# The last leaky step of a four-layer graph network: three engines in turn, or two VectorE passes by halves

**Trace summary.** One profiled execution on the slowest core, in us unless ns is written; L12 is line 12 of the kernel. 1 busy time (PEld: TensorE's weight loads), 2 busy tenths in 40 slices (PEclk: granted clock), 3 DMA queues, 4 the chain that ended last, 5 costly groups with the idle time before them and its releaser, 6 DMA issues.

```text
span 2002.9 us, 40126 instructions
## 1 busy us (share of the span) xinstructions
PE 1755.4 (88%) x15328; PEld 1307.8 (65%) x15328; DVE 1560.4 (78%) x3721; ACT 1167.9 (58%) x2531; POOL 314.6 (16%) x415
## 2 busy tenths in 40 slices
PE   2678999898989989898998989899898999999863
PEld 2456676766767676676757667675766767676733
DVE  5346878788887878888787888878888887888763
ACT  0545658485655748465674946567494756658312
POOL 1101030211202011111202121120202112030010
PEclk7889999999999999999999999999999999999976
DMA  2303030221303022131302112130212203021000
GB/s 86 85 32 85 22 90 18 74 54 33 96 25 93 17 69 54 40 88 33 89 29 54 54 53 76 33 95 23 65 42 59 69 33 95 23 79 29 1 11 11
DMA packets 67582, 106.05 MB, mean 53 GB/s; under 512 B 17856, under 2 KB 28224, under 8 KB 67392
## 3 DMA queue, kind: packets, MB, share of 16 engines
q1 hardware_dynamic: 56896, 78.30, 14.5%
q0 software_dynamic: 10496, 25.18, 4.3%
HBM read 27.92 MB, written 8.39 MB: 18 GB/s over the span
## 4 chain that ended last, share of the span: by engine, by line
PE 49%; DVE 28%; ACT 15%; issue 5%; POOL 1%; SPq 1%; DMA 0%; DVEq 0%; ACTq 0%
PE A_ring L585 8%; PE A_ring L455 7%; PE B_bank L720 6%; PE A_ring L650 6%; PE B_pair L650 6%; DVE B_probsT L1110 6%; DVE probs L982 5%; ACT probs L787 4%; PE A_sums L603 4%; PE A_ring L565 3%; ACT A_probsT L794 3%; PE B_pair L455 3%; PE B_bank L455 2%; ACT B_probsT L849 2%; DVE qk_lo L972 2%
## 5 line engine op out<-in xcount | busy, mean ns | idle before, releaser
L787 ACT ACTIVATE probs<-probs,neg_max 128x512 f32<-128x512 f32 x576 | 417.0, 729 | 120.5 <-DVE neg_max L982 118.4
L982 DVE CUSTOM_DVE_ANT_0 probs<-A_ring,mask 128x512 f32<-128x512 f32 x576 | 387.1, 686 | 103.2 <-PE A_ring L565 86.3
L585 PE MATMUL A_ring<-ident,probs 128*128 128x128 f32 x2304 | 348.2, 276 | 30.0 <-DVE qk_lo L972 13.9
L794 ACT ACTIVATE A_probsT<-A_ring 128x512 f32<-128x512 f32 x576 | 338.4, 601 | 58.5 <-PE A_ring L585 56.4
L585 PEld LDWEIGHTS A_ring<-ident,probs 128*128 128x128 f32 x2304 | 260.5, 140 | 160.8 <-ACT probs L787 94.1
L1110 DVE SCALAR_TENSOR_TENSOR B_probsT<-r_all,gf,adjT 128x512 f32<-128x512 f32 x512 | 352.3, 741 | 6.4 <-ACT r_all L834 4.6
L565 PE MATMUL A_ring<-k_stack,q_stack 128*128 128x512 f32 x512 | 237.0, 469 | 29.2 <-ACT A_val L782 11.7
L424 POOL TENSOR_SCALAR adjT<-adjT 128x2048 bf16<-128x2048 bf16 x16 | 30.4, 1899 | 841.3 <-DVE B_probsT L1110 841.3
L565 PEld LDWEIGHTS A_ring<-k_stack,q_stack 128*128 128x128 f32 x512 | 95.5, 189 | 75.7 <-issue 33.1
L720 PE MATMUL B_bank<-B_probsT,B_val 128*32 128x512 f32 x1024 | 136.2, 604 | 4.5 <-DVE B_probsT L1110 3.2
L720 PE MATMUL B_bank<-B_probsT,gf 128*32 128x512 f32 x1024 | 134.9, 599 | 0.0
(11 more groups left out here) (200 smaller groups left out, 3628.7 us busy)
## 6 DMA issues: line engine op xcount, KB each, us to landing
adj_in<-in_adj SPq DMA_DIRECT2D x32, 512.0 KB, 4.7
q_stack<-qk_hi SPq DMA_DIRECT2D x256, 64.0 KB, 2.5
k_stack<-qk_hi SPq DMA_DIRECT2D x256, 64.0 KB, 2.0
x_in<-in_x SPq DMA_DIRECT2D x16, 512.0 KB, 4.0
q_stack<-qk_lo POOLq DMA_DIRECT2D x128, 64.0 KB, 2.3
k_stack<-qk_lo POOLq DMA_DIRECT2D x128, 64.0 KB, 2.4
q_stack<-qk_lo SPq DMA_DIRECT2D x128, 64.0 KB, 2.0
k_stack<-qk_lo SPq DMA_DIRECT2D x128, 64.0 KB, 2.0
```

The costliest lines, as they stand in the source:

```text
L585: mm = pe.transpose(bank[:, m * P:(m + 1) * P], probs[:, k % RING, m * P:(m + 1) * P], ident[:, :])
L787: act.activation(probs[:, k % RING, :], probs[:, k % RING, :], ACT.Exp, scale=-1.0, bias=neg_max[:, k:k + 1], accum_out=den[:, k:k + 1]).t ...
L794: act.activation(A.probsT[:, slot, :], bank, ACT.Copy).then_inc(kept.sem, 1)
L982: dve.tensor_tensor_reduce(out=probs[:, k % RING, :], in0=bank, in1=mask[s][:, t, :], scale=1.0, scalar=3e38, op0=ALU.add, op1=ALU.min, ac ...
```

**Starting point.**

| what | value |
|---|---|
| time, median of 3 runs | 2006.99 us (2006.55 to 2007.7) |
| the profiled execution: its time, its span | 2004.65 us, 2002.9 us |
| granted TensorE clock, mean of the span | 0.972 |
| busy: PE, DVE, ACT, POOL | 1755.4 (88%), 1560.4 (78%), 1167.9 (58%), 314.6 us (16%) |
| chain that ended last, by engine | PE 49%, DVE 28%, ACT 15%, issue 5%, POOL 1% |

**Computes.**

```python
def _L3_gnn_ref(h, W, a, adj):          # ALPHA = 0.2
    Wh = jnp.matmul(h, W)
    ...
    e = _leaky(s_i[:, :, None] + s_j[:, None, :])
    e = jnp.where(adj > 0, e, jnp.float32(-9000000000000000.0))
    attention = jax.nn.softmax(e, axis=1)
    h_prime = jnp.einsum('bij,bjf->bif', attention, Wh)
    return _leaky(h_prime)              # x if x >= 0 else 0.2 * x
...
h = jnp.maximum(_layernorm(x, axis=-1), 0.0)
x = x + _L3_gnn_ref(h, L3_gnn_W, L3_gnn_a, adj)
return x
```

**Patch.** The scale 0.8 moves from the last step to the factor that each value row is multiplied by, so that `B.pair` holds 0.8 times the product o. VectorE then does the leaky step alone, on each half of 128x512: first x += 0.25 * (0.8 o), then x += max(0.8 o, 0). Each half is stored by a DMA of its own, still issued by GpSimd. ScalarE's and GpSimd's arithmetic of this step and the signal `y3_ok` are gone. No other step changes its place in the lists.

```diff
 "DVE":
-  ... A.elu1.0 B.masks_next.2 B.masks_next.3 B.store.0
+  ... A.elu1.0 B.masks_next.2 B.masks_next.3 B.slope.0 B.slope.1 B.store.0 B.store.1
 "ACT":
-  ... B.edges3.2 B.edges3.3 A.elu1.0 B.store.0
+  ... B.edges3.2 B.edges3.3 A.elu1.0
 "POOL":
-  ... A.qk_next.0 A.qk_next.1 B.store.0
+  ... A.qk_next.0 A.qk_next.1 B.store.0 B.store.1
...
 # GpSimd
-def store(b, s, k):
-    pool.wait_ge(y3_ok.sem, y3_ok.at(b, 1))
-    pool.tensor_tensor(x_mid[s][:, :, :], x_mid[s][:, :, :], B.y[:, :, :], ALU.add).then_inc(final_ok.sem, 1)
-    pool.wait_ge(final_ok.sem, final_ok.at(b, 1))
-    pool.dma_start(out_dram[b], x_mid[s][:, :, :]).then_inc(stored.sem, 16)
+def store(b, s, half):
+    tiles = slice(2 * half, 2 * half + 2)
+    pool.wait_ge(final_ok.sem, final_ok.at(b, half + 1))
+    pool.dma_start(out_dram[b, :, tiles, :], x_mid[s][:, tiles, :]).then_inc(stored.sem, 16)
...
 # TensorE, turn_norm_b: before B.pair is written again
-    pe.wait_ge(y3_ok.sem, y3_ok.at(b - 1, 1))
+    pe.wait_ge(final_ok.sem, final_ok.at(b - 1, 2))
...
 # ScalarE
-def store(b, s, k):
-    act.wait_ge(slope_part.sem, slope_part.at(b, 1))
-    act.activation(B.y[:, :, :].rearrange("p t d -> p (t d)"), B.pair[:, :], ACT.Relu,
-                   scale=1 - SLOPE).then_inc(y3_ok.sem, 1)
...
 # VectorE
-    dve.tensor_scalar(B.val[:, j, :], B.val[:, j, :], rden3[:, j:j + 1], None, ALU.mult).then_inc(val3_ok.sem, 1)
+    dve.tensor_scalar(B.val[:, j, :], B.val[:, j, :], rden3[:, j:j + 1], 1 - SLOPE,
+                      ALU.mult, ALU.mult).then_inc(val3_ok.sem, 1)
-def store(b, s, k):
-    dve.wait_ge(o3_psum.sem, o3_psum.at(b, 2))
-    dve.scalar_tensor_tensor(out=x_mid[s][:, :, :].rearrange("p t d -> p (t d)"), in0=B.pair[:, :],
-                             scalar=SLOPE, in1=x_mid[s][:, :, :].rearrange("p t d -> p (t d)"),
-                             op0=ALU.mult, op1=ALU.add).then_inc(slope_part.sem, 1)
+def half_of(s, half):
+    return x_mid[s][:, 2 * half:2 * half + 2, :].rearrange("p t d -> p (t d)"), B.pair[:, half * N:(half + 1) * N]
+def slope(b, s, half):
+    x, o = half_of(s, half)
+    dve.wait_ge(o3_psum.sem, o3_psum.at(b, half + 1))
+    dve.scalar_tensor_tensor(out=x, in0=o, scalar=SLOPE / (1 - SLOPE), in1=x,
+                             op0=ALU.mult, op1=ALU.add).then_inc(slope_part.sem, 1)
+def store(b, s, half):
+    x, o = half_of(s, half)
+    dve.wait_ge(slope_part.sem, slope_part.at(b, half + 1))
+    dve.scalar_tensor_tensor(out=x, in0=o, scalar=0.0, in1=x,
+                             op0=ALU.max, op1=ALU.add).then_inc(final_ok.sem, 1)
```

More of the change, by code:

```diff
@@ L113 @@
         B.edges3.1 B.edges3.2 B.edges3.3 B.masks_next.0 B.values3.0 B.values3.1 B.values3.2 B.values3.3
-        B.masks_next.1 A.pv1.0 A.elu1.0 B.masks_next.2 B.masks_next.3 B.store.0
+        B.masks_next.1 A.pv1.0 A.elu1.0 B.masks_next.2 B.masks_next.3 B.slope.0 B.slope.1 B.store.0 B.store.1
     """,
@@ L126 @@
         B.edge_sums3.1 B.edge_sums3.2 A.qk_next.0 B.edge_sums3.3 A.qk_next.1 A.turn.35 B.edges3.0 B.edges3.1
-        B.edges3.2 B.edges3.3 A.elu1.0 B.store.0
+        B.edges3.2 B.edges3.3 A.elu1.0
     """,
@@ L130 @@
         B.stats.0 A.qk.2 A.qk.3 B.elu2.0 A.stats.1 B.stats.1 A.edges_next.0 A.edges_next.1 A.stats_next.0
-        A.qk_next.0 A.qk_next.1 B.store.0
+        A.qk_next.0 A.qk_next.1 B.store.0 B.store.1
     """,
@@ L243, in build @@
         stacked_rest = [signal(f"{n}_stacked_rest", C * STACK_REST) for n in "qk"]
-        stored = signal("stored", 16)
+        stored = signal("stored", 32)
         for S, norms, turns in ((A, 2, 3), (B, 2, 2)):
@@ L310, in build @@
         o3_psum = signal("o3_psum", 2)
-        y3_ok = signal("y3_ok")
-        slope_part = signal("slope_part")
-        final_ok = signal("final_ok")
+        slope_part = signal("slope_part", 2)
+        final_ok = signal("final_ok", 2)
         raw = A.probsT[:, :, :].rearrange("p w (c d) -> p w c d", c=C)
@@ L444, in _ @@
                            ("B", "elu2"): edge_mask, ("B", "store"): store})
-            pool.wait_ge(stored.sem, stored.at(BATCH - 1, 16))
+            pool.wait_ge(stored.sem, stored.at(BATCH - 1, 32))
         @block.tensor
@@ L872, in _ @@
                           ("B", "spread"): spread, ("B", "copy2"): copy2, ("B", "elu2"): elu2,
-                          ("B", "v3"): v3, ("B", "edge_sums3"): edge_sums3, ("B", "edges3"): edges3, ("B", "store"): store})
+                          ("B", "v3"): v3, ("B", "edge_sums3"): edge_sums3, ("B", "edges3"): edges3})
         @block.vector
@@ L1009, in wo @@
                 if later(b, 2):
-                    dve.wait_ge(stored.sem, stored.at(b - 2, 16))
+                    dve.wait_ge(stored.sem, stored.at(b - 2, 32))
                 for half in range(2):
@@ L1175, in _ @@
                           ("B", "out2"): out2, ("B", "elu2"): elu2, ("B", "edge_sums3"): edge_sums3, ("B", "edges3"): edges3, ("B", "values3"): values3,
-                          ("B", "store"): store})
+                          ("B", "slope"): slope, ("B", "store"): store})
 _INS = ["x", "adj", "L0_gnn_Wq", "L0_gnn_Wk", "L0_gnn_Wv", "L0_gnn_Wo", "L1_gnn_W", "L1_gnn_b", "L1_gnn_attn",
```

**After the run.** The edit hardly moved the run time (-0.34%).

The changed kernel takes 1998.24 us (median of 6 runs, 1997.7 to 2002.64), the kernel before beside it 2005.64 us (6 runs, 2003.38 to 2007.7). The ratio is 0.9966, with a 95% interval of 0.9954 to 0.9979: faster by 0.34%, about 7 us. The profiled execution took 1998.89 us with a span of 1997.1 us, against 2004.65 and 2002.9 before, so the traces differ by 5.8 us.

The account below looks back on a forecast made before the run. TensorE, left alone, was taken to absorb most boundary gains, while the end's chain is bare. Savings of 2.8 (end), 0.3 (smaller store) and 1 us (15 boundaries), about 4 us, gave 2003.0 us, range 1998.5 to 2006.0.

Parts of the forecast that it names:

- the mechanism: At batch boundaries and the kernel's end: GpSimd's add disappears, VectorE does four half passes of about 0.69 us instead.
- 1 us for 15 boundaries: Between one batch's last product and the next batch's first layer: 0 to 0.1 us kept per boundary.
- 3.1 us for the end: At the kernel's end, where nothing overlaps: 2.8 us saved up to the store issue, 0.3 us from the smaller store.
- The stall: At the boundary, VectorE's 1.79 us variance step looks held by GpSimd's 2.37 us add; about 1.6 us of stall removed.
- What a boundary keeps: At each boundary VectorE comes free some 0.7 us earlier, most of which meets unchanged TensorE; 0 to 0.1 us kept.
- The way to the slower side: Long variance step not caused by GpSimd: 0.84 us lost at 15 boundaries, 2016.6 us; slower by over 0.2% had 0.05.
- 2.8 us from the leaky step to the issue: At the kernel's end: last store issued about 2.2 us after the leaky start instead of 4.99, saving 2.8 us.
- the smaller store: At the kernel's end: a store of half the size may land some tenths earlier, counted as 0.3 us.

**Why the prediction was right, and which terms of its sum missed.**

The forecast was 2003.0 us (range 1998.5 to 2006.0), 4 us below the 2006.99 us then known of before. The measured median is 1998.24 us, beside a kernel before that now had 2005.64; the ratio of 0.9966 applied to 2006.99 gives 2000.2 us, inside the range, while the median itself lies 0.3 us below it. "Faster by over 0.2%" had been given a chance of 0.47, "within 0.2%" 0.48; it came out 0.34% faster. The direction and the mechanism held, and the size was too small. That the total still fell near is in part luck: the sum had 1 us for 15 boundaries and 3.1 us for the end, and the traces show 1.74 us for the first 14, 3.04 for the round behind the fifteenth and 1.42 for the end, so one term was far too small and another twice too large.

**The main cause.** In the kernel before, GpSimd's 2.4 us add (128x1024) of the leaky step lay across VectorE's small variance step, which so took 1.79 us and not 0.17, and ahead of GpSimd's own inverse root. The change removes that add. The changed kernel with nothing but an unused GpSimd add of that size put back took 2006.01 us, a ratio to the kernel before of 1.0002 where the changed kernel has 0.9966. This shows that such an add costs as much as the change had won, but it is not the old one in its place: it freed VectorE 0.26 us later than the old one did, and in the traces that kernel paid at the fourteen boundaries (1621.96 us from the first to the fifteenth, against 1620.40 before and 1618.66 after the change) and kept the shorter last round (84.61 us) and end (9.73 us). Halves are not needed: with whole passes on VectorE and one store the ratio was 0.9978. Nor is the choice of engine: with all three engines kept but each pass halved, so that the add ends just as VectorE gets to the variance step (0.27 us), it was 0.9979. How the 7 us divide between VectorE held at the boundaries, the late inverse root in the last round and the shorter end is known from single traces only; the kernel before with the variance step moved to GpSimd, so that VectorE is not held, had a ratio of 0.9993 (0.9983 to 1.0003), which is not told from no change.

**The stall, read rightly.** The prediction took the long variance step for a wait on GpSimd's add, from two ends 0.03 us apart. Three traces bear it out: the step ended within 0.03 us of the end of an add placed differently in each, after 1.79, 1.39 and 0.27 us. The Trainium skill, page "SBUF — State Buffer", section "Who interferes with whom", says that GpSimd's ports are VectorE's second pair, that an instruction which needs that pair holds it for its whole length, and that `tensor_scalar` is among VectorE's forms that can take it. By that rule the traces agree: the variance step is a `tensor_scalar` and waits, while the statistics, with an add beside a part of them, run at 1.40 us for four, as without it.

**What a boundary keeps.** The estimate was that most of the freed VectorE time meets TensorE, 0 to 0.1 us being kept at each boundary. Measured over the 14 boundaries between two batches of both streams: 1.74 us, 0.12 each, with a spread of 0.66 us between two traces of equal arithmetic. VectorE came free 0.87 us sooner (some 0.7 were forecast), waited 0.37 us for TensorE and began its row minima 0.50 us sooner; ScalarE's second split copy, which waits for TensorE, began 0.02 us sooner. This step was right to its accuracy. The way to the slower side, that the long variance step stays and the longer passes are not hidden, did not come about: the step took 0.17 us, and VectorE now waits there.

**The term that was too small: 15 boundaries taken as alike.** The sum used "about 1 us over 15". The fifteenth opens the last round, in which stream A has nothing left and nothing covers stream B's layer norm. There the normalisation began 6.94 us behind the last product of the round before it, and 5.00 after the change, 1.94 us sooner, since GpSimd's inverse root no longer stands behind its add. The round was 3.04 us shorter (87.19 to 84.15), and TensorE's clock differed in it as well. The windows of the last round, in order for the kernel before, the changed one and the changed one with one store (the first line names the columns):

```profile
core 0: us, PE busy (x) PEld busy (x) DVE busy (x) ACT busy (x) POOL busy (x), PEclk, DMA share, GB/s
...
1904.50:1991.70 87.20, 51.41 (x265) 30.70 (x264) 49.76 (x103) 18.76 (x33) 7.09 (x5) 0.73 0.02 6
```

```profile
1903.20:1987.40 84.20, 50.19 (x265) 29.89 (x264) 49.51 (x106) 17.71 (x32) 5.44 (x5) 0.76 0.02 7
```

```profile
1905.90:1990.70 84.80, 50.90 (x264) 30.45 (x264) 49.52 (x106) 17.70 (x32) 4.74 (x4) 0.74 0.02 7
```

The mean granted clock of the round was 0.73 before and 0.76 after; the lower level, 1.2 GHz, was granted for 47.8 us of it before and for 41.0 us after. The kernel with one store did the arithmetic of the changed kernel at 0.74 (44.4 us at the lower level) and took 0.71 us longer. Two more traces show that neither the normalisation nor the clock alone gives the length. With the unused add put back, the normalisation began 1.24 us later than in the changed kernel at the same 41.0 us of lower clock, and the round was only 0.46 us longer. In the kernel before with its variance step on GpSimd, it began 0.45 us later than before and the round was 1.67 us shorter, with 37.5 us at the lower level. So how much of the 3.04 us comes from the earlier normalisation and how much from the clock stays open.

**The term that was too large: the end.** Expected were 2.8 us from the leaky step to the issue and 0.3 us from the smaller store. The wait for the store ended 8.46 us behind the last product before and 5.16 after, 3.30 us sooner, so up to there the term was right. But the drain that closes GpSimd's list behind that wait, which the sum left out, grew from 2.28 to 4.16 us, so that the end shrank by 1.42 us only. With one store in place of two it was 2.28 us again and the end 8.34 us, against 9.72 with two.

**The rest.** The traces give 5.8 us: 6.2 saved behind the first boundary, and 0.44 lost ahead of anything changed. The timed runs give about 7 us, with an interval of 4 to 9. The stretch ahead of the first boundary alone varied from 284.1 to 288.4 us among the profiled executions of the eight kernels, with the same work in it.

**What to carry to other kernels.**

When a tiny VectorE instruction shows a duration far above its usual one, look for a GpSimd instruction that ends at the same moment: then the remedy is to move or cut that one, and which engine does the arithmetic matters less than where it lies. Price a repeated boundary once for the rounds that another stream covers and once for the round that nothing covers; here the single bare round was 3.04 us shorter, with TensorE's clock differing too, and fourteen covered ones 1.74 us together. Before two such stretches are compared, compare TensorE's granted clock in them: 3.4 us at 1.2 GHz in one interval went with 1.4 to 1.7 us of its length, about as much as the whole gain at fourteen boundaries. And check a halved final store against the whole end of the span, not up to the landing.

**What the runs showed of the hardware that was not expected.**

The drain that closes GpSimd's list behind the final wait took 2.28 us in all four kernels with one store per batch and 4.16 us in all four with two. Whether the number of stores near the end or over the whole run sets it was not tried. A store issue on GpSimd took 791 ns (median) for 512 KB before and 742 ns for 256 KB after, so halving the size hardly made one cheaper; from issue to landing it was 3.4 and 2.7 us.

A GpSimd add of 128x1024 took 2.34 to 2.38 us with two different inputs and 1.91 us where both inputs and the output were one tile.
